# Taking the routing norm's statistics of seven batches inside the second cross-attention

### Which function is being tuned?

```python
def _layernorm(x, axis=-1, eps=1e-05):
    m = jnp.mean(x, axis=axis, keepdims=True)
    v = jnp.var(x, axis=axis, keepdims=True)
    return (x - m) / jnp.sqrt(v + eps)
...
    x = x + _L1_attn_ref(_layernorm(x, axis=-1), ...)
    x = x + _L1_xattn_ref(_layernorm(x, axis=-1), ctx_1024, ctx_1024, ...)
    x = x + _L1_ffn_ref(_layernorm(x, axis=-1), ...)
```

### Which lines change?

For batches 0 to 6 (`EARLY = 7`) the mean, the variance and the power of the routing norm are now taken in the second cross-attention, behind the batch's bias, and kept in two small SBUF tensors that both phases see. The routing phase only applies them; batch 7 is done there as before.

```diff
@@ -28,6 +28,7 @@
 B, T, D = 8, 512, 256
+EARLY = 7
 P = 128
@@ -72,6 +73,11 @@
     r.ps = es.enter_context(nc.psum_tensor("ps", [P, 8 * BANK], F32))
+
+
+def routing_norm(nc, es, r):
+    r.mo_mv = es.enter_context(nc.sbuf_tensor("nx_mv", [P, EARLY, NJ, 2], F32))
+    r.mo_rstd = es.enter_context(nc.sbuf_tensor("nx_rstd", [P, EARLY, NJ], F32))
@@ -1011,6 +1017,7 @@
         r.x1_queries = nc.dram_tensor("x1_queries", (2, 2, P, NC, T), F16, kind="Internal").ap()
+        routing_norm(nc, es, r)
         with ExitStack() as es1:
@@ -1658,7 +1665,7 @@
           "AV": (49, 53, 55, 57), "OT": (54, 56, 58, 58), "TO": (65, 68, 70, 73), "Y": (70, 70, 70, 71), "YS": (62, 66), "YT": (78, 78),
-          "OUT": (85, 85), "RES": (78, 85), "BIAS": 80}
+          "OUT": (85, 85), "RES": (78, 85), "BIAS": 80, "MSTAT": 94, "MRSTD": 90}
 CROSS1_PERIOD = 40
@@ -1689,6 +1696,8 @@
                              "out_read", "x_ready"))
+        mstats, mvar = sb("mstats", [P, NJ, 6]), sb("mvar", [P, NJ])
+        mo_step, mo_var, mo_rstd = sem("mo_step"), sem("mo_var"), sem("mo_rstd")
         place, K = CROSS1, CROSS1_PERIOD
@@ -1779,6 +1788,7 @@
                         stack(b)
+            sp.wait_ge(mo_rstd, EARLY)
@@ -1840,6 +1850,10 @@
                     add_bias(b)
+                for b, _ in due(t, "MRSTD"):
+                    if b < EARLY:
+                        pool.wait_ge(mo_var, b + 1)
+                        pool.tensor_tensor(r.mo_rstd[:, b, :], mvar[:], norm.power[:], ALU.pow).then_inc(mo_rstd, 1)
@@ -1946,6 +1960,19 @@
+            def routing_statistics(b):
+                ve.wait_ge(x_ready, b + 1)
+                for j in range(NJ):
+                    ve.bn_stats(mstats[:, j, :], r.X[:, b * BT + j * D:b * BT + (j + 1) * D]).then_inc(mo_step, 1)
+                ve.wait_ge(mo_step, 2 * NJ * b + NJ)
+                ve.memset(norm.pad[:], 0.0)
+                for i in range(NJ):
+                    ve.bn_aggr(r.mo_mv[:, b, i, :], mstats[:, i, :]).then_inc(mo_step, 1)
+                ve.wait_ge(mo_step, 2 * NJ * (b + 1))
+                if b:
+                    ve.wait_ge(mo_rstd, b)
+                ve.tensor_scalar(mvar[:], r.mo_mv[:, b, :, 1], LN_EPS, None, ALU.add).then_inc(mo_var, 1)
+
             ve.memset(qs[:, 0].rearrange("p i t -> p (i t)").bitcast(F32), 0.0).then_inc(cleared[0], 1)
@@ -1979,6 +2006,9 @@
                     statistics(b, j)
+                for b, _ in due(t, "MSTAT"):
+                    if b < EARLY:
+                        routing_statistics(b)
                 for b, _ in due(t, "APPLY"):
@@ -2311,7 +2341,8 @@
                 for b, _ in due(t, "RSTD"):
-                    norm.pool(pool, b)
+                    if b >= EARLY:
+                        norm.pool(pool, b - EARLY)
                 for b, i in due(t, "HL"):
@@ -2429,8 +2460,26 @@
+            def statistics(b):
+                f = b - EARLY
+                for j in range(NJ):
+                    ve.bn_stats(norm.stats[:, j, :], r.X[:, b * BT + j * D:b * BT + (j + 1) * D]).then_inc(norm.step, 1)
+                ve.wait_ge(norm.step, 2 * NJ * f + NJ)
+                ve.memset(norm.pad[:], 0.0)
+                for j in range(NJ):
+                    ve.bn_aggr(norm.mv[:, j, :], norm.stats[:, j, :]).then_inc(norm.step, 1)
+                ve.wait_ge(norm.step, 2 * NJ * (f + 1))
+                ve.tensor_scalar(norm.var[:], norm.mv[:, :, 1], LN_EPS, None, ALU.add).then_inc(norm.var_ready, 1)
+
             def apply(b):
-                norm.apply(ve, r, b, (lambda: ve.wait_ge(hi_ready, b)) if b else None)
+                if b >= EARLY:
+                    ve.wait_ge(norm.rstd_ready, b - EARLY + 1)
+                if b:
+                    ve.wait_ge(hi_ready, b)
+                for j in range(NJ):
+                    mean, rstd = (r.mo_mv[:, b, j, 0:1], r.mo_rstd[:, b, j:j + 1]) if b < EARLY else (norm.mv[:, j, 0:1], norm.rstd[:, j:j + 1])
+                    last = ve.tensor_scalar(norm.xn[:, j, :], r.X[:, b * BT + j * D:b * BT + (j + 1) * D], mean, rstd, ALU.subtract, ALU.mult)
+                last.then_inc(norm.xn_ready, 1)
@@ -2552,7 +2601,8 @@
                 for b, _ in due(t, "STAT"):
-                    norm.statistics(ve, r, b)
+                    if b >= EARLY:
+                        statistics(b)
                 for b, half in due(t, "UPD"):
```

### What does the profiler show before the change?

The page is one execution under the profiler, slowest core; times in us unless marked ns, Lnnn a source line. Parts: engine busy times, 40 slices in busy tenths (PEclk is TensorE's granted clock), DMA queues, the critical chain, the costliest instruction groups (busy, mean ns, idle before and its releaser), DMA issues. The chain is left out here.

```text
span 2098.6 us, 34511 instructions
## 1 busy us (share of the span) xinstructions
PE 1635.3 (78%) x11482; PEld 807.2 (38%) x11498; DVE 1292.7 (62%) x3528; ACT 1060.7 (51%) x1463; POOL 979.1 (47%) x987
## 2 busy tenths in 40 slices
PE   4888888888778888267777776467765877899996
PEld 2222222222245456123333333344432444465664
DVE  2667777777158898246666665454527874455555
ACT  2367766666546698135555555245535652233331
POOL 3144545541347740446777776345524872222222
PEclk8589999999879999668888888689986988999999
DMA  5432343330040000333333330222214433677766
GB/s 104 66 58 51 53 64 67 62 51 2 1 129 1 1 1 1 54 52 52 52 52 52 52 52 14 73 47 54 58 23 150 135 132 92 130 139 141 136 127 256
DMA packets 228031, 148.80 MB, mean 71 GB/s; under 512 B 144796, under 2 KB 212508, under 8 KB 227708
## 3 DMA queue, kind: packets, MB, share of 16 engines
q1 hardware_dynamic: 211156, 127.78, 31.1%
q0 software_dynamic: 6480, 18.23, 2.5%
q10 hardware_dynamic: 10224, 0.59, 0.4%
HBM read 69.94 MB, written 47.55 MB: 56 GB/s over the span
## 5 line engine op out<-in xcount | busy, mean ns | idle before, releaser
L653 ACT ACTIVATE at_pexp<-ps 128x1024 f32<-128x1024 f32 (+3 forms) x480 | 385.4, 825 | 198.9 <-PE ps L890 197.8
L714 DVE TENSOR_REDUCE at_mx<-ps 128x1 f32<-128x512 f32 x512 | 324.1, 684 | 139.7 <-PE ps L897 137.7
L897 PE MATMUL ps<-at_ks,at_qs 48*128 48x512 f16 (+3 forms) x1024 | 288.0, 356 | 91.5 <-DVE at_mx L714 42.3
L890 PE MATMUL ps<-at_qs,at_ks 50*128 50x512 f16 (+4 forms) x1024 | 248.6, 340 | 28.8 <-DMA at_qs<-at_mhl 22.8
L950 PE MATMUL ps<-at_pexp,at_vaug 128*32 128x512 f32 (+4 forms) x2048 | 222.6, 528 | 15.1 <-issue 11.5
L161 PE MATMUL ps<-mo_wall,mo_xw 128*128 x852 | 197.5, 382 | 12.5 <-DMA mo_xw<-mo_xs 10.1
L2322 POOL DMA_INDIRECT mo_yd<-mo_xn,mo_idu x71 | 68.1, 959 | 240.1 <-DVE mo_xn L2583 232.7
L716 DVE CUSTOM_DVE_ANT_0 at_junk<-ps,at_lmask 128x192 bf16<-128x192 f32 x384 | 115.3, 352 | 78.7 <-PE ps L897 78.0
L897 PEld LDWEIGHTS ps<-at_ks,at_qs 48*128 48x128 f16 x1024 | 75.2, 97 | 205.5 <-DVE at_mx L714 121.7
L890 PEld LDWEIGHTS ps<-at_qs,at_ks 50*128 50x128 f16 x1024 | 69.9, 97 | 175.0 <-issue 87.9
L161 PEld LDWEIGHTS ps<-mo_wall,mo_xw 128*128 128x128 f16 x852 | 82.9, 98 | 103.1 <-issue 18.9
(11 more groups left out here) (392 smaller groups left out, 3653.4 us busy)
## 6 DMA issues: line engine op xcount, KB each, us to landing
at_qs<-at_scratch SPq DMA_DIRECT2D x96, 128.0 KB, 6.7
at_ks<-at_scratch SPq DMA_DIRECT2D x96, 128.0 KB, 7.3
at_scratch<-at_qkh SPq DMA_DIRECT2D x64, 128.0 KB, 1.8
at_scratch<-at_qkl SPq DMA_DIRECT2D x64, 128.0 KB, 1.8
mo_wall<-mo_yd SPq DMA_DIRECT2D x16, 512.0 KB, 10.9
x_qs<-x_queries SPq DMA_DIRECT2D x48, 128.0 KB
mo_stage<-in_m_gate SPq DMA_DIRECT2D x9, 512.0 KB, 3.5
mo_stage<-in_m_up SPq DMA_DIRECT2D x9, 512.0 KB, 3.6
```

The lines of the kernel that those rows point to most:

```text
L653: last = act.activation(columns(pexp[:, U % 2, hh], at, n, stride, width), columns(banks(r, ST[S % 2], 2), at, n, stride, width), ACT.Exp, ...
L714: last = ve.reduce_max(out, score, AX.X)
L890: return nc.tensor.matmul(banks(r, ST[(b * K + k) % 2], 2)[:, piece.at:piece.at + piece.n], ks[rows, b % 2, h // 2, piece.idx * P:(piece.i ...
L897: return nc.tensor.matmul(banks(r, MX[i % 2])[:, piece.at:piece.at + piece.n], qs[rows, (n // 2) % 2, h // 2, piece.idx * P:(piece.idx + 1 ...
```

### How fast was the old version?

| | |
|---|---|
| time, median of 3 runs | 2101.02 us (2096.52 to 2107.84) |
| the profiled execution | 2100.66 us, span 2098.6 us |
| busy share of the span | PE 78%, DVE 62%, ACT 51%, POOL 47% |
| second cross-attention, 1410 to 1450 us | of 40 us: PE 31.48, DVE 20.38, ACT 21.04, POOL 20.59 |
| routing, 1600 to 1630 us | of 30 us: PE 21.58, DVE 26.08, ACT 19.14, POOL 21.37 |
| routing, 1660 to 1690 us | of 30 us: PE 23.36, DVE 25.10, ACT 18.05, POOL 23.67 |

### What happened to the run time?

New time over old: 1.0055, so slower.

| | before | after |
|---|---|---|
| time, median of 6 runs each | 2101.65 us (2092.10 to 2107.84) | 2114.74 us (2105.94 to 2115.65) |
| ratio to before | | 1.0055, 95% interval 1.0032 to 1.0078 |
| the profiled execution: span | 2098.6 us | 2103.9 us |

The kernel became slower by 0.55%, which is 11.6 us (6.7 to 16.4 us); the two medians alone differ by 13.1 us. The profiled execution of the kernel after is the fastest of its six, so its span shows less than that; the stages show where the time went.

What follows compares the result with a forecast made beforehand. The prediction took the cross-attention as a loop through all engines with TensorE issuing in order, and VectorE as routing's fullest engine. It summed 2101 + 14 - 11 = 2104 us, range 2091 to 2117 us.

Steps and rivals of the forecast that it cites:

- 14 us lost in the cross-attention: Second cross-attention: the added routing statistics and pow delay five batches by 3.1 us each, 15.5 us, less some slack: 14 us.
- 11 us won in the routing: Routing stage: VectorE sheds 15.9 us of statistics, GpSimd seven pows of 1 to 2 us; partly given back, 11 us.
- about no change as the likeliest case: Whole kernel: time within 0.5% of before, chance 0.56; slower by over 0.5% had 0.23.
- 3.1 us later in five batches: Second cross-attention, batches 0 to 4: routing statistics (about 2.1 us) and pow (about 1.03 us) delay the norm's application.
- next to no slack: Second cross-attention: attention's pow follows the bias at once, and TensorE's transposes already waited 0.49 us for the split.
- 15.5 us reckoned before slack: Second cross-attention: TensorE issues in order, so five batches lose 3.1 us each, 15.5 us; with some slack 14 us.
- The head of the stage: Start of routing: first batch saves statistics (about 2.1 us) and pow (1.95 us), less 1.2 us weight split: net 2.8 us.
- The strongest way to the other side: VectorE alone paces routing, returning about 20 us, and half the cross-attention's delay is hidden: 2088 us; faster by over 0.5%: 0.21.

### Why the forecast of almost no change came out 0.55% slower

The forecast was 2104 us: 14 us lost in the cross-attention, 11 us won in the routing, and about no change as the likeliest case, in a range of 2091 to 2117 us. Measured were 2114.74 us against 2101.65 us (ratio 1.0055, interval 1.0032 to 1.0078). The main cause is the place of the new work. It stands ahead of the attention's own norm on VectorE and on GpSimd, so TensorE's transposes of the normed batch wait for it in five batches, 17.0 us longer in all. With the slower matmuls behind these waits that costs 21.1 us in the traces, of which the routing gives back 14.2 us. With the same work moved behind that norm the kernel took 2091.8 us (ratio 0.9926), with a cross-attention of 226.7 us against 226.5 us before the change.

- **Where the delay arises.** The forecast said that the application of the attention's norm would come 3.1 us later in five batches and that this norm chain had next to no slack. That held. The attention's pow began 3.15 us behind the bias instead of 0.10 us, the application 4.26 us behind it instead of 1.24 us, and the two batches without an attention norm beside them lost nothing (21.58 and 23.63 us against 21.57 and 23.60 us). TensorE's idle time in the five batches rose by 15.4 us, against 15.5 us reckoned before slack. That the two agree so closely is in part luck: its wait before the transposes rose by 17.0 us (2.4 to 19.4 us), and 1.6 us of other waits went away. The Trainium skill, PSUM — Partial Sum Buffer, section "Engine vs sequencer instructions", calls the queues of ScalarE, VectorE and GpSimd strictly first in, first out and says that matmuls start in program order. The trace agrees: GpSimd stood idle for 2.14 us at the routing pow, while the attention's pow, whose input was there, stood behind it in the list.
- **The term that failed: the size of the loss.** The forecast priced the loss at the delay alone, 15.5 us, and then took 1.5 us off for slack. The idle time shows nothing to take off, and TensorE also came out of the wait slower, a term that the forecast left out. In the five batches it needed 101.84 us for the matmuls that took 96.19 us before, 5.7 us more; after the wait of one batch the granted clock stood at 0.50, the level of 1.2 GHz, and eight transposes took 1.03 us instead of 0.62 us. With 14 more matmuls put ahead of each wait, TensorE did more work and the five batches took 4.8 us less, in one execution. The Trainium skill, TensorE: Matmul & The Clock Gate, Part 1, section "What's actually happening", says that "the default state is throttled, and activity releases the throttle"; that execution agrees, with transposes at 224 ns instead of 285 ns on average.
- **Which engine's order.** With only GpSimd's pow moved behind the attention's, the kernel took 2098.2 us and the five batches lost 8.4 us instead of 21.1 us. So in the traces the larger part was GpSimd standing at an instruction that waits for work VectorE had not yet done, and the rest VectorE's own 2 us of statistics. The times don't rank the two: the ratio to before went from 1.0055 to 0.9986 with the pow moved, and to 0.9926 with the statistics moved as well.
- **The routing stage.** The forecast gave 11 us back, with VectorE the fullest engine there and the rest lost to the other engines. The stage fell from 178.8 to 164.6 us, by 14.2 us: the mechanism was right, the size too small. VectorE lost 19.1 us of busy time and GpSimd 13.4 us. The head of the stage, forecast at 2.8 us, gave 2.5 us (first application 10.2 us into the stage instead of 12.7 us). With the early statistics kept but not used the routing took 176.8 us, so it is their removal there that shortens it.
- **The sum.** In the traces 21.1 - 14.2 = 6.9 us, against 3 us forecast; the timed runs say 11.6 us (6.7 to 16.4 us). The loss was forecast 7.1 us too small and the gain 3.2 us too small; that these partly cancel is luck, and it kept the sum as near as it is. The remaining few microseconds are not assigned to a cause. The second cross-attention began between 1342.6 and 1352.5 us in six profiled executions, with no change to the work ahead of it, so a single trace can't settle them.

The strongest way to the other side, that the routing returns 20 us and half the delay is hidden, did not come about with this placement. With the work behind the norm chain, the five batches took 122.5 us against 123.7 us before, and the kernel did get faster, by 15.6 us (8.8 to 22.3 us).

### What carries over to other kernels?

Idle time on an engine is only free where the next step that another engine waits for isn't behind it: place added work behind the last link of that chain, not into the first gap that is wide enough. In a fixed list, a helper engine should not stand at an instruction for a later purpose while an instruction for the chain is ready behind it. Price a new wait on TensorE as the wait plus the slower matmuls after it, here 15.4 us of idle time and 5.7 us of longer busy time.

### What did the runs show of the hardware that was not expected?

- TensorE pays for a wait unevenly. With only GpSimd's pow moved, eight transposes took 0.62 us after waits of 1.1 to 1.2 us, and 0.97 to 1.03 us after three waits of 2.83 to 2.84 us. After the change, waits of 3.42 to 5.11 us were followed by 1.03 to 1.04 us and one of 2.43 us by 0.82 us, but the first, of 3.47 us, by 0.62 us and only the next eight transposes took 1.06 us. Before the change one wait of 3.31 us did the same: 0.62 us, then 1.06 us.
- Adding epsilon to 128x4 numbers on VectorE took 0.17 us alone and 1.57 us beside GpSimd's split in the kernel with the work moved: it ended at 1428.82 us, the split at 1428.80 us. The Trainium skill, SBUF — State Buffer, section "Who interferes with whom", says that a VectorE `tensor_scalar` can take the port pair it shares with GpSimd, and that whoever comes second is blocked until the first is done; these two ends agree. It cost no time there: the pow that reads it began at 1428.91 us, as soon as GpSimd was done with the split.
